# Adding the two parts of a softplus: on TensorE and ScalarE in place of GpSimd

**Profiler page.** How to read it: one execution, slowest core, us unless ns; L and a number is a source line. 1 busy time by engine, 2 the same in 40 slices (tenths; PEclk the granted TensorE clock), 3 DMA queues, 4 the chain that set the end, 5 groups by cost and what they waited for, 6 DMA issues and landing times.

```text
span 1163.0 us, 9858 instructions
## 1 busy us (share of the span) xinstructions
PE 1017.7 (88%) x3110; PEld 501.7 (43%) x3110; DVE 916.2 (79%) x812; ACT 642.5 (55%) x941; POOL 810.5 (70%) x247
## 2 busy tenths in 40 slices
PE   5758988988998898898888889898676999999998
PEld 4213333333433333343333334333233867676776
DVE  6199999999999999999999999999994453323323
ACT  1465757656675765667576566747442444434342
POOL 3259999999999999999999999999992100000000
PEclk9779999998999999999999989989888689999999
DMA  3434353444435345343534434355440000000000
GB/s 81 198 132 185 143 215 139 156 181 147 185 143 216 128 165 183 147 185 143 214 134 161 183 147 185 137 204 208 174 127 1 1 1 1 9 0 9 0 9 9
DMA packets 28394, 144.89 MB, mean 125 GB/s; under 512 B 4532, under 2 KB 8132, under 8 KB 11972
## 3 DMA queue, kind: packets, MB, share of 16 engines
q1 hardware_dynamic: 27700, 144.37, 33.1%
q10 hardware_dynamic: 656, 0.07, 0.0%
HBM read 142.33 MB, written 2.10 MB: 124 GB/s over the span
## 4 chain that ended last, share of the span: by engine, by line
PE 33%; DVE 27%; POOL 20%; issue 15%; ACT 4%; DMA 1%; DVEq 0%; POOLq 0%; ACTq 0%; SPq 0%
DVE ring L651 19%; POOL ring L363 12%; PE y_ps L1000 10%; PE da_ps L992 10%; DVE ring L636 6%; PE y_ps L901 4%; PE work L854 3%; POOL dt L340 3%; POOL u L343 3%; POOL ring L354 3%; PE work L976 1%; ACT da_ps L483 1%; ACT L430 1%; PE da_ps L802 1%; ACT L434 1%
## 5 line engine op out<-in xcount | busy, mean ns | idle before, releaser
L363 POOL TENSOR_TENSOR ring<-ring,c_rep 128x2048 f32<-128x2048 f32 x128 | 577.3, 4534 | 28.6 <-DVE ring L651 28.5
L651 DVE TENSOR_TENSOR_SCAN ring<-da_ps,ring 128x1024 f32<-128x1024 f32 x256 | 570.7, 2270 | 5.3 <-ACT da_ps L483 5.3
L901 PE MATMUL y_ps<-ring,ident 128*128 128x512 f32 x1024 | 485.4, 620 | 76.2 <-POOL ring L363 76.0
L483 ACT ACTIVATE da_ps<-dt,decay 128x512 f32<-128x512 f32 x512 | 329.9, 681 | 167.2 <-DVE ring L651 166.6
L901 PEld LDWEIGHTS y_ps<-ring,ident 128*128 128x128 f32 x1024 | 196.1, 197 | 355.9 <-issue 228.4
L636 DVE TENSOR_TENSOR ring<-u_ps,b_rep 128x2048 f32<-128x2048 f32 x96 | 217.7, 2268 | 29.2 <-ACT u_ps L460 14.7
L561 ACT ACTIVATE ring<-da_ps,b_sb 128x512 f32<-128x512 f32 x128 | 88.0, 687 | 125.6 <-PE da_ps L992 123.4
L793 DVE SCALAR_TENSOR_TENSOR b_rep<-y_ps,zs,b_rep 128x128 f32 x128 | 36.0, 344 | 147.3 <-PE y_ps L1000 147.3
L354 POOL TENSOR_TENSOR ring<-u,b_rep 128x2048 f32<-128x2048 f32 x32 | 145.4, 4543 | 0.0
L854 PE MATMUL work<-xpad,w_conv 128*128 128x512 f32 x256 | 126.7, 640 | 21.0 <-ACT xi L420 19.5
L1000 PEld LDWEIGHTS y_ps<-ring 128*128 128x128 f32 x1024 | 118.7, 192 | 13.4 <-issue 13.4
(11 more groups left out here) (147 smaller groups left out, 548.8 us busy)
## 6 DMA issues: line engine op xcount, KB each, us to landing
b_rep<-bc_rows SPq DMA_DIRECT2D x64, 1024.0 KB, 4.6
c_rep<-bc_rows SPq DMA_DIRECT2D x64, 1024.0 KB, 4.6
xpad<-in_L_ffn_W_dram SPq DMA_DIRECT2D x1, 2048.0 KB, 11.0
bc_rows<-xdbl SPq DMA_DIRECT2D x16, 64.0 KB, 1.6
out_dram<-b_rep SPq DMA_DIRECT2D x4, 256.0 KB, 2.3
dt<-in_L_ffn_b_dram SPq DMA_DIRECT2D x1, 512.0 KB, 6.7
ring<-L_conv_mv_in_proj_w_dram SPq DMA_DIRECT2D x1, 256.0 KB, 6.5
ring<-L_conv_mh_in_proj_w_dram SPq DMA_DIRECT2D x1, 256.0 KB, 5.0
```

What stands on the lines that cost most here:

```text
L363: pool.tensor_tensor(ring[:, step % RING, :], ring[:, step % RING, :], c_rep[:, g, :], ALU.mult).then_inc(cmul_done, 1)
L483: act.activation(da_ps[:, CH * (2 * p + i):CH * (2 * p + i) + CH], dt[:, n % 2, d, :], ACT.Exp, scale=decay[:, place(n)[0], d, s:s + 1]).t ...
L651: dve.tensor_tensor_scan(h, a, h, 0.0, ALU.mult, ALU.add).then_inc(scan_done, 1)
L901: ins = pe.matmul(y_ps[d][:, :], ident[:, :], ring[:, step % RING, CH * i:CH * i + CH], start=False, stop=(SG * g + i == S - 1))
```

**Timings so far.**

| what | value |
|---|---|
| median of 3 runs | 1165.9 us (1163.51 to 1166.44) |
| the profiled execution's own time | 1164.75 us |
| its span in the trace | 1163.0 us |
| busy in the span: TensorE, VectorE, ScalarE, GpSimd | 88%, 79%, 55%, 70% |
| 66 to 890 us (the scan stage, 824 us): TensorE, VectorE, ScalarE, GpSimd busy | 717.58, 788.04, 511.14, 786.40 us |
| mean granted TensorE clock in that stretch, as a share of full speed | 0.95 |
| GpSimd's adds of the softplus (line 340) | 16, 2.36 us each |

**Task.**

```python
xi = silu(conv1d(x @ in_proj) + conv_b)
dt, Bm, Cm = split(xi @ x_proj_w.T, [8, 24])
dt = softplus(dt @ dt_w.T + dt_b)
dA = exp(dt[..., None] * A)                    # A = -exp(A_log), 16 states
dBu = (dt * xi)[..., None] * Bm[:, :, None, :]
h = dA_t * h + dBu_t                           # a scan over 32 places
y = sum_k(h * C_t) + xi * D;  y = y * silu(z);  out = y @ out_w.T
```

**Patch.** The sum of the two parts leaves GpSimd. TensorE adds them in the `work` bank, as two identity matmuls for each half, and ScalarE copies the sum to `dt`. These two fills are new entries in the order of the bank, ahead of the output product (`out`). GpSimd's `prep` of the next unit keeps the product and the memset, and stands one step later.

```diff
 def fill_numbers():
     order = [..., ("dt", 0, 0), ("dt", 0, 1),
-             ("x", 1, 0), ("x", 1, 1)]
+             ("sum", 0, 0), ("sum", 0, 1), ("x", 1, 0), ("x", 1, 1)]
...
             order += [("dbl", n + 1, 0), ("dt", n + 1, 0), ("dt", n + 1, 1)]
+        if n + 1 < UNITS:
+            order += [("sum", n + 1, 0), ("sum", n + 1, 1)]
         if n % 2 == 0 and n:
             order += [("out", n - 1, 0)]
...
             def prep(n):
                 h = n % 2
-                pool.wait_ge(ln_done, n + 1)
-                pool.tensor_tensor(dt[:, h, :, :], dt[:, h, :, :], u[:, h, :, :], ALU.add).then_inc(dt_sum, 1)
-                pool.wait_ge(dt_sum, n + 1)
+                pool.wait_ge(emptied, FILL["sum", n, 1])
                 pool.wait_ge(xi_done, n + 1)
                 pool.tensor_tensor(u[:, h, :, :], dt[:, h, :, :], xi[:, h, :, :], ALU.mult).then_inc(u_done, 1)
...
-                if step % 8 == 4 and step // 8 + 1 < UNITS:
+                if step % 8 == 5 and step // 8 + 1 < UNITS:
                     prep(step // 8 + 1)
...
+            def empty_sum(n, d):
+                act.wait_ge(fill, FILL["sum", n, d])
+                act.activation(dt[:, n % 2, d, :], work[:, :], ACT.Copy).then_inc(emptied, 1)
...
             softplus(0)
+            for d in range(ND):
+                empty_sum(0, d)
...
                     if j == 4 and more:
                         softplus(n + 1)
+                    if j == 5 and more:
+                        empty_sum(n + 1, 0)
+                        empty_sum(n + 1, 1)
                     if j == 5 and n % 2 == 0 and n:
                         empty_out(n - 1)
...
+            def fill_sum(n, d):
+                pe.wait_ge(emptied, FILL["sum", n, d] - 1)
+                pe.wait_ge(ln_done, n + 1)
+                pe.matmul(work[:, :], ident[:, :], dt[:, n % 2, d, :], start=True, stop=False)
+                pe.matmul(work[:, :], ident[:, :], u[:, n % 2, d, :], start=False, stop=True).then_inc(fill, 1)
...
             fill_dt(0, 1)
+            fill_sum(0, 0)
+            fill_sum(0, 1)
...
                     if j in (3, 4) and more:
                         fill_dt(n + 1, j - 3)
+                    if j == 5 and more:
+                        fill_sum(n + 1, 0)
+                        fill_sum(n + 1, 1)
                     if j == 5 and n % 2 == 0 and n:
                         fill_out(n - 1)
```

More of the change, by code:

```diff
@@ L172, in build @@
         abs_done, e_done, ln_done = sem("abs_done"), sem("e_done"), sem("ln_done")
-        dt_sum, u_done, dt_ready = sem("dt_sum"), sem("u_done"), sem("dt_ready")
+        u_done, dt_ready = sem("u_done"), sem("dt_ready")
         u_copied = sem("u_copied")
```

**Outcome.** The edit cost 4.9% of the run time.

The kernel takes 1223.14 us, the median of four runs (1220.74 to 1223.55), against 1165.81 us before, again the median of four (1163.51 to 1166.44): 57.3 us slower, a ratio of 1.0491 with a 95% interval of 1.0472 to 1.0511. In the profiled executions the span goes from 1163.0 to 1221.6 us, by 58.6 us.

A forecast was written before the change was run, and what follows sets the result against it. VectorE sets the pace, and the chain through GpSimd decides how early it goes on; 17 us and 30 us make 47 us, plus 1 or 2 for the first unit: 1214 us, 8 times in 10 between 1190 and 1228.

The forecast's parts named there:

- The seven boundaries with an output product: TensorE's two sums and copies ahead of the output product bring VectorE's gate about 4.3 us later each: 30 us together.
- The other eight boundaries: Without an output product, GpSimd's chain from the scan of step 3 grows by 2.2 us a unit: 17 us together.
- The first unit: At the start of the scan stage, where the sum is exposed: 1 or 2 us more.
- The way to the other side: GpSimd's u product comes earlier, TensorE's sums fit idle time, the 1 us gap at 15 boundaries closes: near 1151 us; faster 0.05.

**Why the prediction was right in direction and low by 9 us.**

The change is slower by 57.3 us (1165.81 to 1223.14) because it makes VectorE, which sets the pace, wait in three places: at boundaries between units behind TensorE's sums and ScalarE's copies (30.5 us), at other boundaries behind GpSimd's u product, which came one product later (15.4 us), and in the first unit (10.0 us at its start). The prediction was 1214 us in a range of 1190 to 1228: 48 us of slowdown, of which one term was far too small.

**The seven boundaries with an output product** (predicted +30 us from the gate's delay). This is the largest share. The prediction laid TensorE's queue end to end: two sums, each followed by a copy that frees the one PSUM bank, then the output product, then the sum of step 3, for which VectorE's gate waits. In the trace the gate waits four times 5.19 and three times 6.04 us where it waited 0 in all but one; less the 8.4 us that VectorE waited at these boundaries before, that is +30.5 us. That the size fits so well is in part luck, as two errors of about 1 us cancel. The output product had begun 4.00 us after the start of VectorE's scan beside it, and the sums, in its place, begin 2.74 us after that start; but ScalarE, with two exponentials ahead, takes the first sum 1.04 us after it is filled, which the prediction did not count. With the u product at its old place the kernel was 40.2 us above the kernel before on the same chip; adding on GpSimd at these seven boundaries alone then brought it to 7.8 us, and 31.5 us of that gain are VectorE's waits there. So the sums with their copies cause the wait, and not the output product by itself.

**The other eight boundaries** (predicted +17 us from the chain through GpSimd). GpSimd starts its chain when VectorE has scanned step 3; the change takes a 2.34 us add out of it and lets a product of 4.53 us in ahead of the u product. The waits there went from 8.4 to 23.9 us, +15.4 us. Putting the u product back behind step 4 took the changed kernel from 1223.14 to 1204.88 us and these waits to 10.0 us, and putting the whole preparation one step later in the old kernel cost 71 us, about the full product at each of 15 boundaries. The Trainium skill, "GPSIMD Engine Reference", section 3.1, gives 4497 ns for a float32 `tensor_tensor` add of 2048 elements; the trace agrees, with 4530 ns for a multiplication of that length.

**The first unit** (predicted to give 1 or 2 us) is the step that failed. VectorE starts its first B product at 70.87 us instead of 60.91, and with only this unit's add back on GpSimd the kernel took 1214.68 us and VectorE started at 60.74: 7 to 8.5 us of the 57.3. Two things were missed:
- In the old kernel the convolution of the second unit filled the bank while ScalarE and GpSimd did the softplus (its first half started at 49.84 us). In the new order of the bank it stands behind both sums and starts at 61.39, and ScalarE's program copies u only after it has emptied both halves of that convolution. GpSimd's u is ready at 63.68 and copied at 70.18: the add's length was counted, what had been running beside it was not.
- The sums were priced at TensorE's speed in the full stream, 2.04 us each. Here they took 3.75 us each, the first after 3.62 us of idle time: about 3.5 of the 10.0 us. In the run without sums at the seven boundaries the second of these two happened to find the full clock, and VectorE started at 68.73 us.

The second point is the clock. Granted clock (PEclk, share of full speed) and busy time of the engines in the changed kernel, first for the stretch of these sums and then for the convolution after it:

```profile
50.00:61.30 11.30, 7.49 (x8) 2.35 (x8) 0.00 (x0) 3.42 (x5) 0.00 (x0) 0.54 1.02 428
61.39:70.00 8.61, 7.83 (x18) 3.19 (x18) 0.00 (x0) 1.09 (x2) 6.88 (x3) 1.00 0.43 175
```

0.54 is nearly all of the stretch at 1.2 GHz, 1.00 is 2.4 GHz. The Trainium skill, "TensorE: Matmul & The Clock Gate", Part 1, calls the half clock the default state, which activity lifts; the trace agrees, with 0.54 in the stretch behind the idle time and 1.00 in the convolution after it. The first two instructions of a sum took 2.04 us here and 1.10 us in the full stream.

**The end** was not in the prediction. From the last gate on nothing is changed, and yet the profiled execution takes 283.2 us there instead of 280.8. It is one group of 32 small products for the expert router: 6.99 us instead of 4.61, with a granted clock of 0.50 instead of 0.80. Of the profiles of five variants of the changed kernel and the kernel before, two show these 2.4 us too and three do not; what decides it stays open.

**The way to the other side** was that GpSimd uses its freed 2.34 us to come earlier and TensorE's sums fit into idle time. In the changed kernel GpSimd did not come earlier: its waits for VectorE's scan grew from 28.5 to 112.0 us, by its relief of 36.5 us and by most of the time that the kernel became longer. GpSimd was nearly full, but it stood in a chain that starts with VectorE's scan, and a chain that had become longer by a product. With the two bad places mended (the u product behind step 4, no sums where an output product stands) the kernel still took 1171.41 us, 7.8 above the kernel before on the same chip. At the eight boundaries that kept the relief the wait ahead of the B product did go, but 0.80 us at the gate, behind TensorE's sums, came for its 1.05 us (2.94 at one of them): there was no more than 1.05 us a boundary to win, and the sums took it.

**What to carry to other kernels.**

Before work is moved off a busy engine, follow the chain that goes through it and ask where that chain starts: if its first link is the engine that sets the pace, a shorter link can win no more than the idle time in which that engine waits for the chain's end, here 1.05 us at a boundary. Then price the move at the engine that receives it by what stands behind it in its queue and in a shared buffer: here 2 us sums, nearly harmless at eight boundaries, held a gate for 5 to 6 us at the other seven, and shut out work that had run for free in the first unit. Where such a chain decides, a place one step later in an in-order program costs about the whole of the step that is let in ahead: with the whole preparation moved in the kernel before, 4.5 us at each boundary.

**What the runs showed of the hardware.**

The clock of TensorE can drop inside a busy stage, and the idle time directly ahead does not decide it alone. At the boundary with the first sum at 371.09 us, TensorE had been idle for 2.66 us; the first sum then took 3.63 us at a granted clock of 0.59, and the second, at 1.00, about 2 us (1.12 + 1.02 with their overlap). These are the stretches of the two sums in the changed kernel:

```profile
371.00:375.20 4.20, 3.63 (x4) 1.18 (x4) 4.20 (x3) 2.88 (x5) 4.20 (x1) 0.59 0.32 129
375.40:377.30 1.90, 1.89 (x5) 0.94 (x6) 1.90 (x2) 0.00 (x0) 1.90 (x2) 1.00 0.50 78
```

At the boundary of 263.20 us, after 2.66 us of idle time as well, the clock stayed at 1.00, and so it did at 423.57 us after 1.88 us; each of the sums there took about 2 us. But in the kernel with only the first unit's add back on GpSimd, TensorE idled 1.89 us ahead of one pair of sums, the granted clock was 0.80 over the first of them and 0.50 over the second, and the gate waited 9.55 us. Where the sums stood behind the sum of step 3, TensorE idled 3.60 us between the two at one boundary, and the second ran at a granted clock of 0.58. What decides it in these runs stays open.

What a slow sum costs depends on what waits for it. At the boundary of 371.09 us VectorE lost nothing: its 1.49 + 1.49 us there are no more than the 0.80 + 2.19 us at 263.20, as GpSimd's chain ended last at both. With an output product behind the sums, the 9.55 us stand for 6.05.
